# Mixture-of-experts routers: an idle GpSimd while VectorE picks, a one-pass choice of replaced experts, and silus and ups stored apart

## The diff under test

GpSimd subtracts the low halves of the first `early` chunks before the router is decided (2, 4 and 3 chunks in the second, third and fourth FFN), then waits for `r_wrep`, and only then goes on. ScalarE rounds these chunks before the router's exponential. `ahead` becomes 2, 5 and 3. ScalarE stores silu and up separately, and VectorE multiplies both and `Wb` later (two products for each stored half instead of one). In the third router a kept second choice is itself a candidate of the maximum, with the similarity 0.5 on the diagonal; this takes out three instructions on 32 values per token and GpSimd's sums, and adds one of 1,024 elements and widens one to 1,024. The routers read the logits straight from PSUM; the copy of them stays in the fourth alone.

```diff
-FFN1 = Ffn("l1", "n4", 8, 2, 8)
-FFN2 = Ffn("l2", "n6", 32, 8, 24, ahead=4)
-FFN3 = Ffn("l3", "n8", 32, 2, 4, gated=False, ahead=3)
+FFN1 = Ffn("l1", "n4", 8, 2, 8, ahead=2, early=2)
+FFN2 = Ffn("l2", "n6", 32, 8, 24, ahead=5, early=4)
+FFN3 = Ffn("l3", "n8", 32, 2, 4, gated=False, ahead=3, early=3)
...
-                if not f.ahead:
-                    f.loop(pool, step, 1)
-                    return
-                step(1, 1)
-                for c in range(f.ahead):
-                    if f.gated:
-                        gated_products(f, c)
-                    if c + 2 <= min(f.ahead, f.C - 1):
-                        step(c + 2, c % 2)
-                    if f is FFN2 and c == 1:
-                        weights_that_stay()
+                for c in range(1, f.early):
+                    step(c, c % 2)
+                if f.early:
+                    pool.wait_ge(sem("r_wrep"), n + 1)
+                for c in range(max(f.early, 1), min(f.ahead + 1, f.C)):
+                    step(c, c % 2)
                 f.loop(pool, step, f.ahead + 1)
...
-                for c in range(f.ahead):
+                    next_weights(f, 1)
+                for c in range(f.early):
                     store(f, c)
...
+                if f.ahead:
+                    for c in range(f.early, min(f.ahead + 1, f.C)):
+                        next_weights(f, c)
...
+            def next_weights(f, c):
                 for part in range(2):
-                    weights_high(f, (1, 16), 1, part)
+                    weights_high(f, (c, 16 * (c // 2 + 1)), c % 2, part)
+
+            def early_weights(f):
+                for c in range(1, f.early):
+                    next_weights(f, c)
...
                     if f.gated:
-                        act.activation(t, ps[:, 2 * hf + 1, 0:HT], ACT.Copy)
-                        if c:
-                            act.wait_ge(sem("ffn_stored"), 2 * c + hf - 1)
-                        act.activation(sg[hf][:, :], ps[:, 2 * hf, 0:HT], ACT.Silu).then_inc(sem("ffn_silu"), 1)
+                        act.activation(stored[f.index][2 * n + 1], ps[:, 2 * hf + 1, 0:HT], ACT.Copy)
+                        act.activation(stored[f.index][2 * n], ps[:, 2 * hf, 0:HT], ACT.Silu).then_inc(sem("ffn_silu"), 1)
...
             tokens_high(FFN2)
-            second_weights(FFN2)
+            early_weights(FFN2)
             router("l2r", FFN2)
...
+                for c in range(f.early):
+                    both(c)
                 weight_rows(r)
-                if f.ahead:
-                    for hf in range(2):
-                        gu(f.ahead, f.ahead % 2, hf)
+                for c in range(f.early, f.ahead):
+                    both(c)
+                if f.early == f.ahead and f.ahead:
+                    both(f.ahead)
...
                 for c in range(f.ahead):
                     for hf in range(2):
                         down(c, c % 2, hf, c == 0)
+                    if c == 0 and f.early < f.ahead:
+                        both(f.ahead)
...
-                    add(dve.tensor_scalar(far_of, rank, 0.0, FAR, ALU.is_equal, ALU.mult))
+                    link(dve.tensor_tensor(v4(ranked), o[:, :, 4:8, :], by_expert(v3(rank)), ALU.add))
+                    add(dve.tensor_scalar(far_of, ranked, 0.0, FAR, ALU.is_equal, ALU.mult))
...
                     link(dve.tensor_reduce(best, v4(near), AX.X, ALU.max))
-                    dve.scalar_tensor_tensor(kept_w, best, 0.5, w8[:, :, 4:8], ALU.is_lt, ALU.mult).then_inc(sem("l2r_kept"), 1)
-                    add(dve.tensor_scalar(keep, best, 0.5, None, ALU.is_lt))
                     link(dve.tensor_tensor(v4(tied), v4(near), by_slot(best), ALU.is_equal))
-                    link(dve.tensor_tensor(v4(tied), v4(tied), by_expert(v3(rank)), ALU.mult))
+                    link(dve.tensor_tensor(tied, tied, ranked, ALU.mult))
                     link(dve.tensor_reduce(lead, v4(tied), AX.X, ALU.max))
-
-                    link(dve.scalar_tensor_tensor(lead, keep, 8.0, lead, ALU.mult, ALU.add))
                     link(dve.tensor_tensor(v4(near), v4(tied), by_slot(lead), ALU.is_equal))
...
-                    dve.wait_ge(sem("l2r_stay"), 1)
-                    link(dve.tensor_tensor(w, v3(rank), v3(rsel), ALU.add))
+                    link(dve.tensor_tensor(w, w, v3(rank), ALU.add))
...
+                    n, wb = 2 * c + hf, Wb[:, hf * HT:(hf + 1) * HT]
                     if f.gated:
-                        dve.wait_ge(sem("ffn_stored"), 2 * c + hf + 1)
+                        a, o = stored[f.index][2 * n], stored[f.index][2 * n + 1]
+                        link(dve.tensor_tensor(a, a, wb, ALU.mult))
                     else:
-                        dve.wait_ge(sem("ffn_silu"), 2 * f.base + 2 * c + hf + 1)
+                        a, o = stored[f.index][n], wb
```

More of the change, by code:

```diff
@@ L50, with __init__ @@
     chunks_before = 0
-    def __init__(self, name, norm, experts, top, chunks, shared=0, gated=True, ahead=0):
+    def __init__(self, name, norm, experts, top, chunks, shared=0, gated=True, ahead=0, early=0):
         self.name, self.E, self.K, self.C, self.shared, self.gated = name, experts, top, chunks, shared, gated
@@ L59, in __init__ @@
         self.cols = DM * (2 if gated else 1) * 128
-        self.ahead = ahead
-        self.head = min(ahead + 1, chunks - 1) if ahead else 3 - chunks % 2
+        self.ahead, self.early = ahead, early
+        self.head = 3 - chunks % 2
+        if ahead:
+            self.head = ahead + 1 + (chunks - ahead) % 2 if ahead + 1 < chunks else chunks - 1
     def loop(self, eng, step, first=0):
@@ L220, in build @@
             half("gap0", 22832)
-            kept = [half("kept3", 2 * D)]
-            half("gap1", 3152)
-            kept = [half(f"kept{i}", 2 * D) for i in range(3)] + kept
+            wide = [(half(f"wide{i}h", WC), half(f"wide{i}l", WC)) for i in range(2)]
+            half("gap1", 592)
+            thin = [(half(f"thin{i}h", D), half(f"thin{i}l", D)) for i in range(2)]
         tail = sb("tail", [128, 6208])
@@ L292, in build @@
         ranked = ar(4160, B * 4 * 32, Q)
-        stay = ar(5190, B * 4 * 32, Q)
+        far_of = ar(5190, B * 4 * 32, Q)
         rank = ar(6220, B * 32, Q)
@@ L296, in build @@
         best = ar(6490, B * 4, Q).rearrange("p (b j) -> p b j", b=B)
-        keep = ar(6530, B * 4, Q).rearrange("p (b j) -> p b j", b=B)
-        kept_w = ar(6570, B * 4, Q).rearrange("p (b j) -> p b j", b=B)
         lead = ar(6610, B * 4, Q).rearrange("p (b j) -> p b j", b=B)
@@ L301, in build @@
         secT = ar(6810, TOK)
-        far_of = ar(7700, B * 32, Q)
         kstk = ar(0, 11552).bitcast(BF16).rearrange("p (h k) -> p h k", h=HEADS)
@@ L336, in build, with later, halves_of @@
         anym = [ar(26776 + 2 * i, 1, Q) for i in range(2)]
[L338 to L342, removed]
+        def later(at, n):
+            return [ar(at + HT * i, HT) for i in range(n)]
+        stored = {1: later(14808, 8), 2: later(11920, 14) + later(18500, 6), 3: later(11920, 6)}
+        def halves_of(f, c, k, part):
             a, z = ((0, f.cols), (f.cols, f.cols + D))[part]
-            if part and isinstance(c, int) and c < f.ahead:
-                return kept[c]
-            return both[k][:, a:z]
+            hi, lo = whi[k], wlo[k]
+            if isinstance(c, int) and c < f.early:
+                if f is FFN1:
+                    if part:
+                        hi, lo = wide[0]
+                        a, z = D * c, D * c + D
+                elif c >= 2:
+                    hi, lo = wide[c - 2]
+                elif part:
+                    hi, lo = thin[c]
+                    a, z = 0, D
+            return hi[:, a:z], lo[:, a:z]
         block = ctx.enter_context(nc.Block())
@@ L570, in step @@
                             wait_register("ffn_hl", 2 * f.base + 2 * c - 2)
-                        pool.tensor_tensor(halves_of(f, c, k, part, down_lo, wlo), wraw[k][:, a:z],
-                                           halves_of(f, c, k, part, down_hi, whi), ALU.subtract).then_inc(sem("ffn_wl"), 1)
+                        hi, lo = halves_of(f, c, k, part)
+                        pool.tensor_tensor(lo, wraw[k][:, a:z], hi, ALU.subtract).then_inc(sem("ffn_wl"), 1)
                 pool.wait_ge(sem("xn"), xn_count(f.norm))
@@ L578, in low_halves @@
                     pool.tensor_tensor(xlo[:, m, :], xnT[:, m, :], xhi[:, m, :], ALU.subtract).then_inc(sem("xlo"), 1)
-                if not f.ahead:
-                    f.loop(pool, step, 1)
-                    return
-                step(1, 1)
-                for c in range(f.ahead):
-                    if f.gated:
-                        gated_products(f, c)
-                    if c + 2 <= min(f.ahead, f.C - 1):
-                        step(c + 2, c % 2)
-                    if f is FFN2 and c == 1:
-                        weights_that_stay()
-                f.loop(pool, step, f.ahead + 1)
```

(91 more changed lines are left out.)

## The program it belongs to

```python
probs = softmax(x @ gate_weight.T)
top_value, idx = top_k(probs, 8)
weights = top_value / clip(sum(top_value), 1e-12)
sim = similarity with a diagonal of 1
prim, sec = idx[:, :4], idx[:, 4:]
cand = sim[sec[:, :, None], prim[:, None, :]]
best_sim, best_i = max(cand, -1), argmax(cand, -1)
new_sec = where(best_sim < 0.5, sec, prim[best_i])
combine = sum(one_hot(concat([prim, new_sec])) * weights[..., None], 1)
for e in range(32):                       # 96 hidden features each
    g, u = split(x @ gate_up[e].T)
    y = y + (silu(g) * u) @ down[e].T * combine[:, e]
```

## Where the time went without the edit

| | us |
|---|---|
| median of 3 runs (1157.91 to 1161.90) | 1161.68 |
| the profiled execution's own time | 1153.92 |
| its span | 1152.2 |
| TensorE busy (PE) | 1007.6 |
| VectorE busy (DVE) | 804.5 |
| ScalarE busy (ACT) | 520.7 |
| GpSimd busy (POOL) | 304.7 |

### Its profile

One profiled execution on the slowest core, in us unless ns is written; L12 is line 12 of the kernel. 1 busy time (PEld: TensorE's weight loads), 2 busy tenths in 40 slices (PEclk: granted clock), 3 DMA queues, 4 the chain that ended last, 5 costly groups with the idle time before them and its releaser, 6 DMA issues.

```text
span 1152.2 us, 25777 instructions
## 1 busy us (share of the span) xinstructions
PE 1007.6 (87%) x8924; PEld 806.4 (70%) x8924; DVE 804.5 (70%) x1453; ACT 520.7 (45%) x1202; POOL 304.7 (26%) x460
## 2 busy tenths in 40 slices
PE   0498999996998999999988979998689999699986
PEld 0287999996566667776778855666679999456575
DVE  6997787887877788888835554443956555587744
ACT  1046656662466677777744312322434444233332
POOL 1124333332322343233333210003713233101030
PEclk9998999998599999999979989997989999899979
DMA  9656677761288699888511706981101215087400
GB/s 311 214 178 161 195 225 213 197 194 41 39 156 157 140 179 189 166 166 178 100 43 45 222 31 228 328 280 31 42 15 55 68 55 188 21 308 280 152 19 28
DMA packets 54867, 168.16 MB, mean 146 GB/s; under 512 B 10849, under 2 KB 29567, under 8 KB 49695
## 3 DMA queue, kind: packets, MB, share of 16 engines
q1 hardware_dynamic: 54816, 167.50, 53.3%
HBM read 145.77 MB, written 21.71 MB: 145 GB/s over the span
## 4 chain that ended last, share of the span: by engine, by line
PE 73%; DVE 15%; issue 4%; POOL 4%; ACT 2%; DMA 1%; SPq 0%; DVEq 0%; POOLq 0%; ACTq 0%
PE ps L1003 69%; POOL sb_wlo L571 3%; DVE sb_mx L1736 2%; PE ps L1334 2%; DVE sb_hlo L1617 1%; DMA sb_arena<-in_ctxP 1%; DVE sb_sg L1594 1%; DVE sb_stat L1382 1%; DVE sb_xnT L1435 1%; ACT sb_sg L833 1%; DVE sb_x L1666 1%; PE ps L1048 1%; PE ps L1170 1%; DVE sb_arena L1568 1%; POOL sb_rstd L559 0%
## 5 line engine op out<-in xcount | busy, mean ns | idle before, releaser
L1736 DVE TENSOR_REDUCE sb_mx<-ps 100x1 f32<-100x482 f32 x384 | 228.4, 652 | 41.3 <-PE ps L1003 34.5
L571 POOL TENSOR_TENSOR sb_wlo<-sb_wraw,sb_whi 128x512 fp32r<-128x512 f32 (+1 forms) x115 | 132.2, 1152 | 267.2 <-DVE sb_hlo L1617 189.2
L1003 PE MATMUL ps<-sb_arena 128*100 128x256 f32 (+10 forms) x660 | 188.7, 434 | 6.2 <-DVE sb_arena L1784 3.7
L1003 PE MATMUL ps<-sb_xhi,sb_whi 128*128 128x400 f32 x472 | 171.6, 364 | 8.2 <-DVE sb_hb L1601 3.0
L1003 PE MATMUL ps<-sb_xlo,sb_whi 128*128 128x400 f32 x472 | 168.3, 357 | 0.0
L1003 PE MATMUL ps<-sb_xhi,sb_wlo 128*128 128x400 f32 x472 | 167.4, 355 | 0.0
L1003 PEld LDWEIGHTS ps<-sb_arena 128*100 128x100 f32 (+4 forms) x660 | 106.8, 170 | 79.4 <-issue 52.4
L1003 PE MATMUL ps<-sb_tail,sb_arena 97*128 97x100 bf16 (+3 forms) x2304 | 135.3, 225 | 3.9 <-issue 3.8
L1003 PEld LDWEIGHTS ps<-sb_tail,sb_arena 97*128 97x128 bf16 (+3 forms) x2304 | 106.3, 101 | 39.7 <-issue 24.6
L1594 DVE TENSOR_TENSOR sb_sg<-sb_sg,sb_Wb 128x400 f32<-128x400 f32 x100 | 65.0, 650 | 98.7 <-ACT sb_sg L833 95.5
L833 ACT ACTIVATE sb_sg<-ps 128x400 f32<-128x400 f32 x102 | 51.6, 505 | 159.4 <-PE ps L1003 159.4
(11 more groups left out here) (224 smaller groups left out, 1694.5 us busy)
## 6 DMA issues: line engine op xcount, KB each, us to landing
sb_arena<-in_ctxB SPq DMA_DIRECT2D x16, 1536.0 KB, 10.7
sb_arena<-in_ctxT SPq DMA_DIRECT2D x16, 1444.0 KB, 10.0
sb_wraw<-in_l_w SPq DMA_DIRECT2D x49, 384.0 KB, 3.1
sb_arena<-parts SPq DMA_DIRECT2D x32, 541.5 KB, 6.1
parts<-sb_arena SPq DMA_DIRECT2D x52, 270.8 KB, 3.9
sb_arena<-in_ctxP SPq DMA_DIRECT2D x18, 722.0 KB, 13.2
sb_arena<-in_ctxA SPq DMA_DIRECT2D x24, 512.0 KB, 8.7
sb_arena<-parts SPq DMA_DIRECT2D x32, 361.0 KB, 7.3
```

The costliest lines, as they stand in the source:

```text
L571: pool.tensor_tensor(halves_of(f, c, k, part, down_lo, wlo), wraw[k][:, a:z], halves_of(f, c, k, part, down_hi, whi), ALU.subtract).then_i ...
L1003: return pe.matmul(o, l, r, start=start, stop=stop, **kw)
L1736: dve.tensor_reduce(mx[:, h % GRP, j:j + 1], ps[0:Q, j, 0:AW], AX.X, ALU.max).then_inc(sem("l1_amax"), 1)
```

## Expected

The prediction took VectorE, stretched by GpSimd, to bound the third FFN's router. A gain of 7 us there and 1.5 us in the other FFNs made 8.5 us, giving 1153 us, range 1147 to 1159.

## Timing with the edit

New time over old: 0.9913, so faster.

The changed kernel takes 1150.47 us (median of 4 runs, 1147.67 to 1151.95), the kernel before 1160.62 us in the same comparison (4 runs, 1157.91 to 1161.90). The ratio is 0.9913 with a 95% interval of 0.9885 to 0.9940: 0.9% faster.

The account below looks back on a forecast made before the run.

Parts of the forecast that it names:

- VectorE's router was the limit, and GpSimd stretched it: Third router: VectorE sets the time, stretched while GpSimd runs; 1,024 elements take 3.01 us beside GpSimd, 1.22 us after.
- About 14.5 us out of the router, 1.7 us back: Third router, 36.4 us: idle GpSimd and removed operations save about 14.5 us; the new and widened operations return about 1.7.
- The new wait of the exponential: Third router: ScalarE rounds chunk 3 first, so the exponential moves from 803.97 to about 808; router some 8 us shorter.
- One microsecond lost behind the router, by VectorE's doubled products: Third FFN behind its router: five stored chunks fed at about 3.6 us each instead of 2.7; 7 us gain counted.
- The second FFN to gain about 1 us, its early chunk filling part of a 3 us wait: Second FFN: its earlier chunk fills about 1 us of a 3 us wait, part of 1.5 us in all.
- The fourth router 1 us, the first its copy: Fourth router loses about 1 us of stretching, the first saves its copy; with the second FFN 1.5 us in all.

## Afterwards

### Why the prediction was right, and where it was not

The forecast was 1153 us with a range of 1147 to 1159 and faster as the likeliest case; measured were 1150.47 us against 1160.62, 0.9% faster (interval of the ratio 0.9885 to 0.9940). The main cause is the third FFN's router: from the logits to the expert weights VectorE needs 27.45 us instead of 36.43, and the FFN with its router is 9.08 us shorter in the profiles. TensorE, which had finished its early chunks and stood idle 12.78 us there, now waits 2.85 us.

- **VectorE's router was the limit, and GpSimd stretched it: right.** The same operations that took 1.28 us (64 elements) and 3.01 us (1,024) beside GpSimd take 0.22 and 1.23 us without it. With twelve needless subtractions given to GpSimd while VectorE picks the experts, and nothing changed on VectorE, the router took 33.27 us instead of 27.45 and the kernel 1154.69 us, a ratio of 0.9976 to the kernel before in place of 0.9913. This is shown, not only read off. The Trainium skill's page "SBUF — State Buffer", section "Who interferes with whom", says that a VectorE instruction with two SBUF inputs contends with a GpSimd instruction that reads SBUF, and that a reduction does not; the traces agree: a reduction of 1,024 elements took 1.22 us beside GpSimd in the kernel before (826.87 us), and 1.22 us without it in the changed kernel.
- **About 14.5 us out of the router, 1.7 us back: right in size.** The router lost 8.98 us although VectorE's wait for the exponential became 3.9 us longer; 12.9 us is the sum without that, against 12.8 us forecast. The two halves, rule and quiet GpSimd, don't simply add up from rows: with the new choice rule alone, and GpSimd working on without its sums, the router took 30.81 us. The three operations that stood at 8 us, and the sums with them, gave only 5.6 us, since the following operations met GpSimd instead. The other 7.3 us are what is left, by subtraction, for GpSimd's other work and the 0.46 us of the logits' copy.
- **The new wait of the exponential: right in its place, too dear in the sum.** VectorE's idle time grew from 0.49 to 4.42 us, by the load of chunk 3, as forecast. But with the exponential moved ahead of that rounding the expert weights came only 2.30 us earlier and the FFN ended only 1.37 us earlier, which is less than two profiles with the same third FFN differ (175.43 and 176.99 us): GpSimd's subtraction then falls into VectorE's pick of the experts, and TensorE, which waits 0.75 us for the expert weights there, waits 1.27 us more for GpSimd's next low half.
- **One microsecond lost behind the router, by VectorE's doubled products: not seen, and not resolved.** From the start of the copy of the expert weights to the end of the third FFN it is 148.77 us before and 148.67 us after, so 9.08 us arrived where I counted 7. TensorE's waits for VectorE's products in that stretch sum to 2.4 us before and 2.6 after, so the slower feeding, a stored chunk every 3.16 us where 3.6 was forecast, is nearly covered, as the gate-and-up step put between was to do. But the whole stretch varies by more than the microsecond in question: 148.31 and 148.77 us in the two profiles with one product, 148.67 to 150.11 in the four with two.
- **The second FFN to gain about 1 us, its early chunk filling part of a 3 us wait: wrong.** It took 63.06 us instead of 60.98, and 61.79 us with that part undone; six profiles put the cost at about 1.3 us. The step that failed is to credit the filled wait and not see what queues behind the filler. TensorE runs the transposes of the expert weights only after the second chunk's products, 5.1 us after the handover, and the chunk after that is rounded only behind the second chunk's stores, so TensorE then waits 2.25 us for its low half. Over the stretch TensorE stands idle 4.3 to 4.4 us in the three profiles without the early chunk and 4.5 to 4.8 us in the three with it. That is the missing gain; most of the cost lies in the same 296 products taking longer (56.6 to 57.5 us without, 57.9 to 58.6 with), and its cause stays open.
- **The fourth router 1 us, the first its copy: half right.** The fourth FFN with its router is 1.25 us shorter. The first router, without its copy, is 0.33 us shorter, but its FFN ends at the same time (275.14 and 275.12 us): TensorE's wait before the transposes fell from 0.62 to 0.22 us, and its wait behind them grew from 1.08 to 1.48.

The FFN stages of the two profiles sum to 8.3 us gained, against 8.5 us forecast and 10.2 us between the medians. That they meet so closely is luck: two misses of opposite sign lie in that sum. The third FFN's gain was forecast 2 us too small by these two profiles (0.5 us by the other profile with the same third FFN), the second FFN's 2 to 3 us too large.

### What to carry to other kernels

Where VectorE alone sets the end of a stretch, look for operations that take several times the length of their equals in shape, and at what GpSimd does just then. Moving GpSimd's work out of the stretch can be worth as much as shortening the instructions (about 7 us by subtraction here, against 5.6), and removing stretched instructions can give less than their rows say (5.6 of 8 us here), because the next ones meet the same work. Work moved ahead of a stretch to keep another engine quiet brings its own loads along; see which instructions now stand behind them, on TensorE and on ScalarE.

### What the runs showed of the hardware

One VectorE instruction can last as long as a whole row of GpSimd instructions. The operation of 32 elements that took 6.01 us, from 828.13 to 834.14 us, in the kernel before ended when the last of these six on GpSimd did, at 834.09 us:

```profile
828.21 2.01 POOL L597 TENSOR_TENSOR sb_arena<-sb_arena,sb_sg 128x400 f32<-128x400 f32 x2
830.18 1.94 POOL L571 TENSOR_TENSOR sb_wlo<-sb_wraw,sb_whi 128x512 fp32r<-128x512 f32 x2
832.08 2.01 POOL L597 TENSOR_TENSOR sb_arena<-sb_arena,sb_sg 128x400 f32<-128x400 f32 x2
```

They follow each other without a gap and are hardly stretched themselves (1.0 us each). In the kernel with twelve subtractions added, where each waited for the one before to end, the subtractions took 1.2 us each and no VectorE operation beside them was stretched by more than 0.7 us: the two engines took turns. What decides between the two stays open: in the kernel with the new choice rule alone the same six GpSimd instructions, again without a gap, took 10.3 us (824.51 to 834.85 us) instead of 5.9, and VectorE's operations beside them got through in 1.13 to 1.97 us each. The page named above, "SBUF — State Buffer" of the Trainium skill, section "SBUF: two separate sides", describes the shared ports as held by whoever starts first for the whole instruction; in the row of 6.01 us the loser seems to have waited through six of them, which the end times suggest and no run isolated.
